# Graph convolution and slice attention: group results stored in order without accumulation, degrees counted in the preparation

**Trace summary.** The page is one execution under the profiler, slowest core; times in us unless marked ns, Lnnn a source line. Parts: engine busy times, 40 slices in busy tenths (PEclk is TensorE's granted clock), DMA queues, the critical chain, the costliest instruction groups (busy, mean ns, idle before and its releaser), DMA issues. The chain is left out here.

```text
span 2859.9 us, 59857 instructions
## 1 busy us (share of the span) xinstructions
PE 2465.4 (86%) x13777; PEld 2066.9 (72%) x13777; DVE 1996.9 (70%) x7088; ACT 1003.8 (35%) x2850; POOL 1968.2 (69%) x2094
## 2 busy tenths in 40 slices
PE   5767888888898989898888888888898898876999
PEld 4556777777786777777777777777777777743888
DVE  5874678777787877777777777777777787753111
ACT  2331134343343433343443434343343434341222
POOL 5664777777777777777777777777777777720333
PEclk9886999999999999999999999999999999995999
DMA  7994545454544455454545445454445444431776
GB/s 204 229 213 158 153 130 135 130 137 126 134 134 132 132 136 137 129 137 132 132 131 134 132 130 139 127 140 130 136 128 137 134 130 132 133 81 58 241 242 204
DMA packets 239278, 412.27 MB, mean 144 GB/s; under 512 B 45424, under 2 KB 157232, under 8 KB 237905
## 3 DMA queue, kind: packets, MB, share of 16 engines
q0 software_dynamic: 95904, 232.95, 32.0%
q1 hardware_dynamic: 143026, 175.34, 20.3%
HBM read 303.08 MB, written 105.05 MB: 143 GB/s over the span
## 5 line engine op out<-in xcount | busy, mean ns | idle before, releaser
L1118 POOL DMA_INDIRECT a_rows<-table,a_idx x1665 | 1634.5, 982 | 508.1 <-issue 446.8
L1321 PEld LDWEIGHTS ap_chunk<-a_spot,a_rows 128*128 128x128 f32 x6660 | 1001.2, 198 | 526.6 <-DVE a_spot L1221 242.1
L1321 PE MATMUL ap_chunk<-a_spot,a_rows 128*128 128x128 f32 x6660 | 1071.2, 286 | 272.0 <-DVE a_acc L1242 210.9
L1302 PE MATMUL ap_acc<-w_sb,a_acc 128*128 128x256 f32 x3552 | 995.6, 394 | 0.0
L1242 DVE TENSOR_TENSOR a_acc<-a_acc,ap_chunk 128x256 f32 x1665 | 686.4, 412 | 179.4 <-PE ap_chunk L1321 170.2
L1221 DVE TENSOR_SCALAR a_spot<-a_count,a_kd 128x128 f32<-128x128 f32 x1665 | 505.5, 304 | 349.5 <-issue 287.1
L1302 PEld LDWEIGHTS ap_acc<-w_sb,a_acc 128*128 128x128 f32 x3552 | 613.7, 198 | 40.6 <-issue 0.7
L1229 DVE SCALAR_TENSOR_TENSOR a_hits<-a_count,a_kd,a_hits 128x128 bf16<-128x128 f32 x1554 | 535.2, 344 | 0.0
L830 ACT ACTIVATE s_ex<-s_lg,s_least 128x64 f32<-128x64 f32 x784 | 261.3, 334 | 440.8 <-DVE s_least L792 440.6
L1150 ACT ACTIVATE a_res<-ap_acc 128x256 f32<-128x256 f32 x111 | 42.8, 386 | 633.2 <-PE ap_acc L1302 633.2
L1523 POOL TENSOR_TENSOR o_xb<-o_sl,o_bo 128x256 f32<-128x256 f32 x98 | 71.2, 727 | 239.7 <-PE op_T L1536 125.9
(11 more groups left out here) (152 smaller groups left out, 1847.4 us busy)
## 6 DMA issues: line engine op xcount, KB each, us to landing
o_sl<-mid SPq DMA_DIRECT2D x98, 384.0 KB, 3.3
a_rows<-table,a_idx POOLq DMA_INDIRECT x1665, 2.8
mid<-s_sw SPq DMA_DIRECT2D x98, 256.0 KB
sums<-a_res POOLq DMA_DIRECT2D x111, 128.5 KB
s_m<-sums SPq DMA_DIRECT2D x98, 128.5 KB
s_bs<-base SPq DMA_DIRECT2D x98, 128.0 KB
mid<-s_xs SPq DMA_DIRECT2D x98, 128.0 KB
out<-o_ot SPq DMA_DIRECT2D x98, 128.0 KB, 2.1
```

Of the source, the lines that this page charges most:

```text
L1118: pool.indirect_dma_start(out=rows[:, b, c, :], out_offset=None, in_=table, in_offset=bass.IndirectOffsetOnAxis(ap=idx[:, b, c:c + 1], axi ...
L1302: e = nc.tensor.matmul(p_acc[:, b, 0:D], acc[:, b, n, :], w_sb[:, n // R, n % R, :], start=(n == 0), stop=(n == DH * R - 1))
L1321: m = nc.tensor.matmul(p_chunk[:, (place * CH + c) % CR, h * P:(h + 1) * P], rows[:, b, c, h * P:(h + 1) * P], spot[:, c % SR, :], start=T ...
```

**Starting point.**

| | us |
|---|---|
| median of 3 runs | 2867.28 (2854.42 to 2870.62) |
| span of the profiled execution | 2859.9 |
| TensorE busy | 2465.4 (86%) |
| VectorE busy | 1996.9 (70%) |
| GpSimd busy | 1968.2 (69%) |
| ScalarE busy | 1003.8 (35%) |

**Task.**

```
h   = layernorm(x)                                  # 12500 nodes x 256, f32
msg = einsum('nd,rde->rne', h, weight)[edge_type, src]   # 212500 edges, 8 types, sorted by dst
m   = segment_sum(msg, dst, 12500)
deg = maximum(segment_sum(1, dst, 12500), 1)
x   = x + h @ sl_w.T + sl_b + m / deg
hx  = layernorm(x)                                  # slice attention over all nodes, 8 heads x 64 slices
sw  = softmax(((hx @ W_x + b_x) @ W_slice + b_slice) / temperature)   # per node and head
tok = einsum('nc,ng->gc', hx @ W_fx + b_fx, sw) / sum of sw, then attention between the 64 tokens
out = x + (sw @ attended tokens) @ W_out + b_out
```

**Modification.** The group result goes to a new tensor `agg` with a plain store that SyncE issues, in the order of the groups; a later store overwrites the rows that it shares with the one before. So that the shared row is whole, VectorE copies the accumulator column of the row that the next group begins with into that group's column 0 (`carry`); the accumulator gets a column more (129 per block, so clearing it takes 2064 elements instead of 2048). The degrees are no longer counted per chunk in the main pass: in each turn of the preparation VectorE compares the 120 lists with 16 local numbers and reduces (`counts`), TensorE places the counts by 17 small matmuls (`window_degrees`), and ScalarE multiplies the group result by the reciprocal degree as it copies it out of PSUM. `sums` is no longer zeroed on this path. The list check gets three more conditions.

```diff
+            sp.dma_start(agg[NP - 2 * P:NP, :].rearrange("(k p) d -> p k d", p=P), zero[:, :, :]).then_inc(zero_out, 16)
...
-                sp.dma_start(flat[:, bass.ds(i * ZERO, ZERO)], zero[:, :]).then_inc(zero_out, 16)
...
-                nc.vector.tensor_scalar(key[:, 1, :], rows[:, 0, :], ow[:, 1:2], None, ALU.subtract).then_inc(planes_ok, 1)
...
+                nc.vector.tensor_scalar(ow[:, 3:4], rows[:, 3, P - 1:P], float(N), ow[:, 1:2], ALU.min, ALU.subtract).then_inc(off_ok, 1)
+                dve.wait_ge(off_ok, i * 3 + 2)
...
+                nc.vector.tensor_scalar(near[:, :], rows[:, 0, :], ow[:, 2:3], None, ALU.subtract).then_inc(count_ok, 1)
+
+            def counts(i, first):
+
+                dve.wait_ge(count_ok, i * 4 + 1)
+                if not first:
+                    dve.wait_ge(counts_ok, i * 3)
+                    dve.wait_ge(deg_ps, i)
+                nc.vector.tensor_tensor(hit[:, :, :], near.rearrange("p (a e) -> p a e", a=1).to_broadcast((MC, LOC, P)),
+                                        loc_id.rearrange("p (l a) -> p l a", a=1).to_broadcast((MC, LOC, P)),
+                                        ALU.is_equal).then_inc(count_ok, 1)
+                nc.vector.tensor_scalar(place[:, :], col_id[:, :], ow[:, 0:1], None, ALU.is_equal)
+                nc.vector.tensor_scalar(alike[:, :], rows[:, 0, :], rows[:, 3, P - 1:P], None, ALU.is_equal).then_inc(count_ok, 1)
+                dve.wait_ge(count_ok, i * 4 + 3)
+                nc.vector.tensor_reduce(cnt[:, :], hit[:, :, :], AX_X, ALU.add).then_inc(counts_ok, 1)
+                nc.vector.tensor_reduce(trail[:, :], alike[:, :], AX_X, ALU.add).then_inc(count_ok, 1)
+                dve.wait_ge(counts_ok, i * 3 + 1)
+                nc.vector.tensor_tensor(of_group[:, :, :], cnt.rearrange("p (l a) -> p l a", a=1).to_broadcast((MC, LOC, MG + 1)),
+                                        member.rearrange("p (a g) -> p a g", a=1).to_broadcast((MC, LOC, MG + 1)),
+                                        ALU.mult).then_inc(counts_ok, 1)
+                dve.wait_ge(count_ok, i * 4 + 4)
+                nc.vector.tensor_scalar(to_next[:, :], ends[:, :], trail[:, 0:1], None, ALU.mult).then_inc(counts_ok, 1)
+
+            def degrees(i):
+
+                dve.wait_ge(deg_ps, i + 1)
+                if not (isinstance(i, int) and i == 0):
+                    dve.wait_ge(deg_ok, i)
+                into = rdeg[:, bass.ds(i * MG, MG + 1)]
+                nc.vector.tensor_tensor(into, into, p_deg[:, 0:MG + 1], ALU.add).then_inc(deg_ok, 1)
...
+                nc.vector.tensor_scalar(over[:, 4:5], rows[:, 0, 0:1], float(N), rows[:, 3, P - 1:P], ALU.min, ALU.subtract).then_inc(bad_ok, 1)
+                nc.vector.tensor_copy(over[:, 5:6], ow[:, 3:4]).then_inc(bad_ok, 1)
+                if first:
+                    nc.vector.tensor_scalar(over[:, 6:7], head[:, :], ow[:, 1:2], None, ALU.mult).then_inc(bad_ok, 1)
+                else:
+                    nc.vector.memset(over[:, 6:7], -1.0).then_inc(bad_ok, 1)
+                dve.wait_ge(bad_ok, i * 15 + 7)
                 nc.vector.tensor_scalar(due[:, :], due[:, :], float(TPB * P), None, ALU.add).then_inc(bad_ok, 1)
-                for n, most in enumerate((0, LOC - 1, WIN - 1, 0)):
+                for n, most in enumerate((0, LOC - 1, WIN - 1, 0, -1, WIN, 0)):
...
+                    if k == 2:
+                        if not first:
+                            degrees(i - 1)
+                        counts(i, first)
+                spans(i, first)
...
+            def window_degrees(i, first):
+
+                pe.wait_ge(counts_ok, i * 3 + 3)
+                if not first:
+                    pe.wait_ge(deg_ok, i)
+                for l in range(LOC):
+                    nc.tensor.matmul(p_deg[:, 0:MG + 1], place[:, LOC - l:LOC - l + P], of_group[:, l, :], start=(l == 0), stop=False)
+                nc.tensor.matmul(p_deg[:, 0:MG + 1], first_col[:, :], to_next[:, :], start=False, stop=True).then_inc(deg_ps, 1)
...
-                for n in range(LATE_PARTS):
-
-                    sp.wait_ge(summed, 3 * n + 1)
-                    zero_sums(sp, n)
-                load_behind(0, LAG)
+                    sp.sem_inc(passed, 1)
+                    load_tile(sp, t, True)
+
+                def store_group(g, b):
+
+                    start = sp.value_load(start_row[0:1, 1, bass.ds(g * CH, 1)], min_val=0, max_val=NP)
+                    behind(sp, accumulated, g * 16)
+                    sp.sem_inc(passed, 1)
+                    sp.wait_ge(res_ok, g + 1)
+                    sp.sem_inc(passed, 1)
+                    sp.dma_start(agg[bass.ds(start, WIN), :], res[:, b, :]).then_inc(accumulated, 16)
 
                 def beside(i, place):
+                    step_now = i * MG + place
+                    known = isinstance(i, int)
+                    if not (known and (step_now < 2 or step_now - 2 >= WORK_GROUPS)):
+                        store_group(step_now - 2, place % 2)
...
-                def accumulate(g, b):
-
-                    start = pool.value_load(start_row[0:1, 1, bass.ds(g * CH, 1)], min_val=0, max_val=NP)
-                    pool.wait_ge(res_ok, g + 1)
-                    pool.sem_inc(passed, 1)
-                    pool.dma_start(sums[bass.ds(start, WIN), 0:MW], res[:, b, :], accum_op=ALU.add).then_inc(accumulated, 16)
...
-                                if c == 5:
-                                    if first and place == 2:
-
-                                        pool.wait_ge(zero_out, 16 * LATE_PARTS)
-                                        pool.sem_inc(passed, 1)
-                                    accumulate(g - 2, b)
-                                if c == CH - 1:
-
-                                    pool.wait_ge(accumulated, (g - 1) * 16)
-                                    pool.sem_inc(passed, 1)
...
-                    nc.scalar.activation(res[:, b, 0:D], p_acc[:, b, 0:D], ACT.Copy)
-                    nc.scalar.activation(res[:, b, D:MW], p_acc[:, b, D:MW], ACT.Copy).then_inc(res_ok, 1)
+                    act.sem_inc(passed, 1)
+                    nc.scalar.activation(res[:, b, :], p_acc[:, b, 0:D], ACT.Copy, scale=rdeg[:, bass.ds(g, 1)]).then_inc(res_ok, 1)
...
-                    nc.vector.tensor_scalar(spot[:, c % SR, :], count[:, :], kd[:, b, 0, c:c + 1], None, ALU.is_equal).then_inc(built, 1)
-                    if c == 0:
-                        if not new:
-
-                            dve.wait_ge(deg_ps, g - 1)
-                        nc.vector.tensor_scalar(hits[:, b, :], count[:, :], kd[:, b, 1, 0:1], None, ALU.is_equal).then_inc(counted, 1)
-                    else:
-                        dve.wait_ge(counted, q)
-                        nc.vector.scalar_tensor_tensor(out=hits[:, b, :], in0=count[:, :], scalar=kd[:, b, 1, c:c + 1], in1=hits[:, b, :],
-                                                       op0=ALU.is_equal, op1=ALU.add).then_inc(counted, 1)
+                    nc.vector.tensor_scalar(spot[:, c % SR, :], count[:, :], kd[:, b, c:c + 1], None, ALU.is_equal).then_inc(built, 1)
+
+                def carry(g, b):
+
+                    off = dve.value_load(start_row[0:1, 2, bass.ds(g * CH - 1, 1)], min_val=0, max_val=WIN)
+                    dve.wait_ge(acc_zero, g + 1)
+                    dve.sem_inc(passed, 1)
+                    dve.wait_ge(added, g * CH)
+                    dve.sem_inc(passed, 1)
+                    nc.vector.tensor_copy(acc[:, b, :, 0:1], acc[:, 1 - b, :, bass.ds(off, 1)]).then_inc(carried, 1)
...
+                            if n == 0 and not early:
+                                carry(g, b)
...
-                        nc.tensor.matmul(p_acc[:, b, D:MW], hits[:, b, :], ones_bf[:, :], start=True, stop=True).then_inc(deg_ps, 1)
```

More of the change, by code:

```diff
@@ L51 @@
 MROWS = NP + 2 * P
+CHECKS = 7
 TRASH = NP + P
@@ L54 @@
 MP = 261
-LATE_PARTS, LATE = 8, DH * R * WIN
-ZERO = (MROWS * MP // P - LATE_PARTS * LATE) // PREPS
-assert (ZERO * PREPS + LATE_PARTS * LATE) * P == MROWS * MP
+AROWS = NP + 2 * P
+WPAD = WIN + 1
+CLEAR = DH * R * WPAD
+GENERAL_PARTS = [(at, min(CLEAR, MROWS * MP // P - at)) for at in range(0, MROWS * MP // P, CLEAR)]
+assert MROWS * MP % P == 0
 H, C, G = 8, 64, 64
@@ L164, in prepare @@
     slb = sb(scope, "p_slb", [P, D])
-    zero = sb(scope, "p_zero", [P, ZERO])
+    zero = sb(scope, "p_zero", [P, 2, D])
     raw = sb(scope, "p_raw", [MC, 4, P], I32)
     rows = sb(scope, "p_rows", [MC, 4, P])
-    key = sb(scope, "p_key", [MC, 2, P])
+    key = sb(scope, "p_key", [MC, P])
+    near = sb(scope, "p_near", [MC, P])
+    alike = sb(scope, "p_alike", [MC, P])
+    hit = sb(scope, "p_hit", [MC, LOC, P], BF16)
+    cnt = sb(scope, "p_cnt", [MC, LOC])
+    trail = sb(scope, "p_trail", [MC, 1])
+    place = sb(scope, "p_place", [MC, LOC + P], BF16)
+    of_group = sb(scope, "p_of_group", [MC, LOC, MG + 1], BF16)
+    to_next = sb(scope, "p_to_next", [MC, MG + 1], BF16)
```

(82 more changed lines are left out.)

126 lines of the change are left out of this document (68 added, 58 removed).

**Outcome.** The kernel now needs 4.3% more time.

The changed kernel takes 2988.95 us, median of four runs (2984.99 to 2991.14), against 2867.53 us before (the three runs above and a fourth): a ratio of 1.043 with a 95% interval of 1.041 to 1.045. It is 121 us slower.

What follows compares the result with a forecast made beforehand. It took GpSimd to bound the main pass, TensorE just behind, and VectorE the changed preparation. Main pass -72, preparation +42 and dropped zeroing at the main pass's start -3 sum to -33 us: 2834 us, range 2785 to 2885.

Steps and rivals of the forecast that it cites:

- The step that failed: the carry: Main pass, just behind VectorE's stop: a register load and a small copy add about 0.3 us a group.
- The preparation: Preparation turns: VectorE becomes the bound, from 15.5 to 18 to 19 us a turn; 3 us times 14, 42 us lost.
- the two passes over 2048 elements: Preparation, VectorE: estimated 2.3 us each; with some fifteen small operations about 6 us more a turn.
- the DMA engines were 0.94 busy: Preparation before the change: DMA engines 0.94 busy; dropping the zeroing helps the transfers.
- GpSimd without slack in the kernel before: Main pass: gathers, gaps and stores fill GpSimd's whole stretch, 20.1 us a group; TensorE a second bound just behind.
- The other gains of the main pass: Main pass: GpSimd's store gone, 1.3 us a group; VectorE's counting gone, about 0.6 us for TensorE; one small matmul gone.
- The strongest way to the other side: Carry lengthens each group's stop as much as other waits shrink, preparation grows 4 us a turn: about 2905 us; slower 0.23.
- that stop stays: Main pass, VectorE: the stop of about 3.3 us once a group, where it loads fifteen offsets, remains.
- -72 us for the main pass: Main pass: 19.5 us a group, 0.65 us times 111, about 72 us gained.

**Why the prediction was wrong.**

The forecast was 2834 us, 33 us faster; the kernel took 2989 us, 121 us slower. The main cause is the carry: per group one register load, one copy and the waits around it, placed where VectorE has just stood still for 3.3 us to load fifteen registers. With the carry left out the changed kernel took 2810 us, 179 us less than with it and 2% less than the kernel before.

- **The step that failed: the carry, forecast at 0.3 us a group, costs 1.59 us a group (21.17 with it, 19.58 us without).** Over 110 groups that is 175 us, where 33 were counted. Three things were missed. First, a register load and a copy together had been put at 0.3 us, but VectorE is idle for 0.80 us before the copy. The load instruction itself takes 0.31 us; its bounds check, the copy's waits and register arithmetic make the rest. With the copy taken from a fixed column and no register the kernel took 2895 us, 94 us less, and the kernel before with one unused register load more took 2940 us, 73 us longer than without. Second, the copy cannot be seen as its 0.18 us: the first add starts only 0.30 us behind it, and TensorE's next chunk sum waits for that add. Copy and waits without the register make 85 us. Third, TensorE's clock. With the carry TensorE idles 3.0 us a group instead of 1.95, and its granted clock in the main pass is 0.94 instead of 0.98; matmuls behind the longer idle times take 1.06 us instead of 0.61 us for four. TensorE is busy 18.4 us a group instead of 17.7, for the same work. The Trainium skill, "TensorE: Matmul & The Clock Gate", section "What's actually happening", says that idleness lowers TensorE to 1.2 GHz and that sustained work releases 2.4 GHz; the trace agrees, with both durations in one stretch. No run changed the clock alone, so the share of it is read from busy times and is not a result of its own.
- **The place does not matter, the length of the stop does.** Loading the register ahead of the fifteen others, with the copy right behind them, took 2981 us, 8 us less. TensorE has two PSUM slots to run ahead on, and a delay before VectorE's first add reaches it nearly whole: the time from a group's last add to the next first one is 1.26 us longer with the carry, and TensorE idles 1.05 us a group more.
- **The preparation: forecast 42 us lost, measured 44.** A turn went from 15.5 to 18.4 us as forecast, with VectorE busy 75.4 of 80 us; the two passes over 2048 elements, put at 2.3 us each, took 2.54 and 2.29 us. Without the counting the first gather, which ends the preparation, came at 264.6 us instead of 304.7, and the kernel took 2928 us, 61 us less; 40 us of that are the preparation. That the DMA engines were 0.94 busy there did not matter once VectorE was slower: they fell to 0.48.
- **GpSimd without slack in the kernel before: right.** When only VectorE's counting was taken from that kernel, GpSimd still never stopped, its gaps staying at 0.3 us. The kernel gained 34 us all the same; in the profiled execution the group became 0.18 us shorter, as much as fifteen gathers did (970 instead of 983 ns each). The forecast held a gather's time fixed. In the changed kernel GpSimd waits 281 us in the main pass, and a gather starts about 25 us before its add instead of 9 us.
- **The other gains of the main pass, from the store and the counting taken away: nearly right in size.** The forecast, 20.15 down to 19.5 us a group with 0.3 us of carry in it, gives them 0.95 us a group; without any carry a group went from 20.38 to 19.58 us, 0.80 us.
- **The strongest way to the other side was named, and sized too small.** It said that the carry might lengthen the stop by as much as the other waits shrink, 2905 us. The stop and what follows it up to the first add grew by 1.26 us, four times the 0.3 us allowed, and the added idle time brought slow matmuls with it.

So the sum had the right terms and one wrong price, on the one term that lay in series with everything: -72 us for the main pass became +84.

**What to carry to other kernels.**

Before work is taken off busy engines, find the place where all of them wait for one: there a new operation costs its whole latency, with the register load, the waits ahead and the wait behind, however small its own busy time is. Price a lone register load by a lone one, not by the mean of a block, and look whether it brings a bounds check that the block skips. And where TensorE is close to the bound, count an added idle time of 1 us at more than 1 us, since the matmuls behind it may run at half the clock: here 1.05 us more idle time came with 0.7 us more busy time a group.

**What the runs showed of the hardware.**

- A block of fifteen register loads on VectorE is one instruction of 3.39 us, 0.23 us a register. One load by itself takes 0.31 us, and 0.74 us with its address, the register arithmetic and the assertion that follow it; no run had it without these.
- In every fourth group (0, 4, 8 and so on) the same block of fifteen took 1.55 us instead of 3.39, and no more than 1.64 us on average in any of the eight kernels, and there the time from last to first add is 3.34 us instead of 5.18 in the changed kernel (group 4 of each eight). These are the groups whose fifteen 4-byte numbers begin at a multiple of 16 bytes in their row. Whether that decides it was not tried. If it does, 1.8 us in each of the other 83 groups are up to an estimated 150 us, more than the whole loss, and the forecast's "that stop stays" need not hold.
- Some operations of the preparation took far longer than their size says. Two of the changed kernel, each with a per-partition scalar and writing bf16; min/median/max ns, then first and last start:

```profile
L493 DVE TENSOR_SCALAR p_to_next<-p_ends,p_trail x14: 228/746/747, 24.0 to 267.3; 120x9 bf16<-120x9 f32 x14
...
L483 DVE TENSOR_SCALAR p_place<-p_col_id,p_ow x14: 287/752/757, 20.9 to 263.2; 120x144 bf16<-120x144 f32 x14
```

  The product of 120x9 took 0.23 us in four of the fourteen turns and 0.75 us in ten. In these ten an elementwise GpSimd operation of 0.72 us started within 0.01 us of it; in three of the four none ran beside it. The operation of 120x144 took 0.29 us in the one turn without a GpSimd operation beside it and 0.75 us in the other thirteen. So the long ones are those beside GpSimd's work; no run took GpSimd's work away.
